# Whole row tiles per core, one-tile causal masks, shared tail products and biases on VectorE in an eight-core attention and expert kernel

## The edit

A core's rows are whole tiles of 128 now (tiles 0 and 2 or 1 and 3 of the sequence), so that only one tile of keys needs a triangular mask; whether the neighbouring tile is later is told by a value in a spare place of the slot. Two head groups share one product for their tails. The biases of queries and keys are added by VectorE, not by a product. The order of all engines is new; the products of zeros are 12 and 3 at the start (before: 12, 1, 2, 2, 2, then 8 ahead of unit 2, and 2, 3 and 8 ahead of unit 5).

```diff
 # order on TensorE (PE_TEXT), start and first units
-spin.12@7 proj.k.ctx0@0 proj.q.0@1 spin.1@2 proj.q.1@2 spin.2@3 v.ctx0@3 spin.2@4 turn_k.ctx0.1@4 turn_k.ctx0.0@5
+spin.12@7 proj.k.ctx0@0 proj.q.0@1 spin.3@2 proj.q.1@2 v.ctx0@3 turn_q.0.0@4 turn_q.0.1@5 turn_k.ctx0.1@6 turn_k.ctx0.0@7
...
 # order on VectorE (DVE_TEXT)
-rest.k.ctx0 low.k.ctx0 rest.q.0 low.q.0 rest.q.1 low.q.1 keep_k_odd.ctx0.1 keep_k_odd.ctx0.0 keep_q.0.0 keep_q.0.1 max.0.2
+sum.k.ctx0 sum.q.0 rest.k.ctx0 rest.q.0 low.k.ctx0 sum.q.1 low.q.0 rest.q.1 low.q.1 keep_q.0.0 keep_q.0.1 keep_k_odd.ctx0.1
...
 # VectorE: the bias, ahead of the split; ScalarE's high part now reads its result in SBUF
+                def add_bias(what, key):
+                    l, n = LAYER[key] if what == "q" else KEY_LAYER[key], wide(what, key)
+                    dve.wait_ge(done["proj"], NTH["proj", what, key])
...
+                    dve.tensor_tensor(rest_of[what, key][:, 0:n].rearrange("p (t d) -> p t d", d=P),
+                                      at_bank("proj", what, key)[:, 0:n].rearrange("p (t d) -> p t d", d=P),
+                                      biases[:, at:at + 1, :].to_broadcast([P, n // P, P]), ALU.add).then_inc(done["sum"], 1)
 # TensorE: projection
-                        pe.matmul(dst[:, t * P:(t + 1) * P], rows_in, weight(l, 1 if what == "k" else 0), start=t == 0, stop=False,
-                                  skip_group_check=True)
-                    last = pe.matmul(dst[:, 0:nt * P].rearrange("p (t d) -> p t d", d=P), one, bias, start=False, stop=True,
-                                     skip_group_check=True)
+                        last = pe.matmul(dst[:, t * P:(t + 1) * P], rows_in, weight(l, 1 if what == "k" else 0), start=True, stop=True)
 # scores_a: causal mask
-                        for end in range(nk, wide_a + 1, nk):
-                            last = pe.matmul(dst[:, end - 2 * P:end], ident16, causal[:, 0:2 * P], start=False, stop=True,
-                                             skip_group_check=True)
+                        own, n = (KEY_TILES[u] - 2) * P, len(heads)
+                        last = pe.matmul(dst[:, 0:wide_a].rearrange("p (h k) -> p h k", k=nk)[:, :, own:own + P], ident16,
+                                         causal[:, 0:P].rearrange("p (o k) -> p o k", o=1).to_broadcast([P, n, P]), start=False, stop=True,
+                                         skip_group_check=True)
 # scores_b: tails, and the mask once per item
-                                last = pe.matmul(dst[:, i * nq:(i + 1) * nq], k_tail[key_sets(u)[0]][:, g, a, :], q_b[u][:, 2 * g + a, :],
-                                                 start=i == 0 and a == 0, stop=a == 1, skip_group_check=True)
+                                last = pe.matmul(dst[SLOT * a:SLOT * (a + 1), i * nq:(i + 1) * nq],
+                                                 k_tail[key_sets(u)[0]][:, 2 * STRIP * pair:2 * STRIP * (pair + 1)], q_b[u][:, pair, :],
+                                                 start=i == 0, stop=True, skip_group_check=True)
...
-                            if LAYER[u] == 1:
-                                end = (i + 1) * n_chunks * nq
-                                last = pe.matmul(dst[:, end - 2 * P:end], ident16, causal[:, 2 * P:], start=False, stop=True,
-                                                 skip_group_check=True)
+                        if LAYER[u] == 1:
+                            n, own = len(item), KEY_TILES[u] - 2
+                            last = pe.matmul(dst[:, 0:n * n_chunks * nq].rearrange("p (h c n) -> p h c n", h=n, c=n_chunks)[:, :, own], ident16,
+                                             causal[:, P:2 * P].rearrange("p (o k) -> p o k", o=1).to_broadcast([P, n, P]), start=False,
+                                             stop=True, skip_group_check=True)
 # times_v: the tail once for two groups (g odd)
-                    for c in range(chunks(u)):
+                    for c in range(max(KEY_TILES[u], 1)):
                         for j in range(GH):
...
+                    for j in range(GH if with_tails else 0):
+                        src = probs_tail[TAIL_SLOT[u, m]][:, j // 2 * nq:(j // 2 + 1) * nq]
+                        last = pe.matmul(dst[strip(j), m * nq:(m + 1) * nq], v_tail[key_sets(u)[0]][:, m, j, :], src, start=False, stop=True,
+                                         skip_group_check=True)
```

More of the change, by code:

```diff
@@ L112 @@
[L112 to L126, removed]
@@ L128 @@
+out.1.1@6 out.1.3@4 h.1.2@2 out.1.0@0 h.1.4@1 share_turn.1@7 h.1.6@3 b2.1@5 h.1.5@2 out.1.4@7 out.1.2@1 out.1.6@5 out.1.7@3
+out.1.5@6
 """
 ACT_TEXT = """
-high.k.ctx0 middle.k.ctx0 high.q.0 middle.q.0 high.q.1 middle.q.1 keep_v.ctx0 keep_k_even.ctx0.1 keep_k_even.ctx0.0
-high.k.ctx2 keep_v.ctx2 middle.k.ctx2 exp.0.0 exp.0.1 exp.0.8 exp.0.3 exp.0.2 exp.0.9 exp.0.5 exp.0.4 exp.0.6 exp.0.7
-keep_o.0 keep_k_even.ctx2.0 exp.1.8 exp.1.1 exp.1.2 keep_back.0 exp.1.3 exp.1.0 exp.1.9 exp.1.4 exp.1.5 exp.1.7 exp.1.6
@@ L134 @@
[L134 to L138, removed]
@@ L139 @@
-keep_back.4 middle.q.5 keep_x.4 gelu.0.5 gelu.0.0 gelu.0.4 gelu.0.6 exp.5.4 exp.5.2 exp.5.0 exp.5.5 exp.5.1 exp.5.3 gelu.0.2
-keep_o.5 gelu.0.7 keep_back.5 gelu.0.1 gelu.0.3 keep_x.5 gelu.1.1 gelu.1.3 gelu.1.0 gelu.1.5 gelu.1.6 gelu.1.7 gelu.1.2
-gelu.1.4
+high.k.ctx0 high.q.0 middle.k.ctx0 middle.q.0 high.q.1 middle.q.1 keep_v.ctx0 keep_k_even.ctx0.1 keep_k_even.ctx0.0 exp.0.1
+exp.0.0 exp.0.8 exp.0.3 exp.0.2 exp.0.4 exp.0.5 exp.0.9 exp.0.7 exp.0.6 keep_v.ctx2 keep_o.0 high.k.ctx2 exp.1.0 exp.1.2
@@ new lines @@
+exp.1.3 keep_back.0 exp.1.1 exp.1.8 exp.1.4 middle.k.ctx2 exp.1.5 exp.1.7 exp.1.9 exp.1.6 keep_k_even.ctx2.0 keep_x.0
+keep_o.1 high.q.2 high.k.self0 middle.q.2 keep_v.self0 middle.k.self0 keep_k_even.ctx2.1 keep_back.1 keep_k_even.self0.0
+keep_k_even.self0.1 keep_x.1 keep_v.self1 high.k.self1 exp.2.0 exp.2.1 middle.k.self1 high.q.3 exp.2.3 exp.2.2 middle.q.3
+keep_k_even.self1.1 keep_k_even.self1.0 exp.2.6 exp.2.4 exp.2.5 exp.2.7 keep_o.2 keep_back.2 exp.3.1 exp.3.2 exp.3.4 exp.3.0
+exp.3.3 exp.3.7 keep_x.2 exp.3.6 exp.3.5 high.q.4 middle.q.4 exp.3.11 exp.3.13 exp.3.8 exp.3.14 exp.3.9 exp.3.10 exp.3.12
@@ L142 @@
+exp.3.15 keep_o.3 exp.4.0 exp.4.1 keep_back.3 exp.4.4 exp.4.2 exp.4.3 exp.4.5 keep_o.4 keep_x.3 high.q.5 keep_back.4
+middle.q.5 keep_x.4 gelu.0.3 gelu.0.6 gelu.0.4 gelu.0.0 exp.5.0 exp.5.4 exp.5.1 exp.5.5 exp.5.2 exp.5.3 gelu.0.2 keep_o.5
+gelu.0.7 keep_back.5 gelu.0.5 gelu.0.1 keep_x.5 gelu.1.7 gelu.1.1 gelu.1.3 gelu.1.0 gelu.1.2 gelu.1.4 gelu.1.6 gelu.1.5
 """
 DVE_TEXT = """
-rest.k.ctx0 low.k.ctx0 rest.q.0 low.q.0 rest.q.1 low.q.1 keep_k_odd.ctx0.1 keep_k_odd.ctx0.0 keep_q.0.0 keep_q.0.1 max.0.2
@@ L146 @@
[L146 to L160, removed]
@@ new lines @@
+max.1.9 max_low.1.0 max.1.12 max.1.10 max.1.14 max_high.1.1 keep_max.1.0 sum.k.ctx2 max_low.1.1 recip.0 normalise.0
+keep_max.1.1 rest.k.ctx2 residual.0 stats.0 low.k.ctx2 z.0 keep_k_odd.ctx2.0 sum.q.2 sum.k.self0 rest.q.2 keep_k_odd.ctx2.1
+rest.k.self0 low.q.2 recip.1 normalise.1 low.k.self0 keep_q.2.0 keep_k_odd.self0.0 residual.1 keep_k_odd.self0.1 stats.1
+max.2.2 max.2.1 z.1 max.2.3 max.2.0 max.2.7 max_high.2.0 max.2.4 max_low.2.0 max.2.5 keep_max.2.0 sum.k.self1 max.2.6
+rest.k.self1 max_high.2.1 sum.q.3 max_low.2.1 low.k.self1 rest.q.3 keep_max.2.1 low.q.3 keep_k_odd.self1.1 keep_k_odd.self1.0
@@ new lines @@
+keep_q.3.0 max.3.11 max.3.1 max.3.0 max.3.2 max.3.7 max.3.4 max.3.3 max.3.6 recip.2 max.3.5 normalise.2 max_high.3.0 max.3.10
+max_low.3.0 max.3.14 keep_max.3.0 residual.2 max.3.15 stats.2 max.3.9 max.3.8 z.2 max.3.13 max.3.12 max_high.3.1 max_low.3.1
+sum.q.4 keep_max.3.1 rest.q.4 low.q.4 keep_q.4.0 max.4.1 max.4.3 max.4.2 max.4.0 max.4.7 max_high.4.0 max.4.5 max_low.4.0
+max.4.4 max.4.6 keep_max.4.0 max_high.4.1 max_low.4.1 recip.3 normalise.3 keep_max.4.1 residual.3 stats.3 z.3 recip.4
+normalise.4 sum.q.5 rest.q.5 low.q.5 residual.4 stats.4 keep_q.5.0 z.4 max.5.2 max.5.5 max.5.7 max.5.0 max.5.3 max.5.4
@@ L162 @@
+max.5.1 max.5.6 max_high.5.0 keep_logits.0 max_low.5.0 max_high.5.1 max_low.5.1 keep_max.5.1 keep_max.5.0 top_two.0 share.0
+keep_share.0 add_b2.0 acc.0.6 acc.0.0 acc.0.4 acc.0.2 recip.5 normalise.5 residual.5 stats.5 acc.0.7 z.5 acc.0.5 acc.0.1
+acc.0.3 stats_out.0 keep_logits.1 last.0 top_two.1 share.1 keep_share.1 add_b2.1 acc.1.1 acc.1.0 acc.1.3 acc.1.4 acc.1.2
+acc.1.6 acc.1.7 acc.1.5 stats_out.1 last.1
 """
 POOL_TEXT = """
-copy_high.k.ctx0 copy_middle.k.ctx0 copy_high.q.0 copy_middle.q.0 copy_high.q.1 tails.ctx0 copy_middle.q.1 zeros.ctx2
@@ L166 @@
[L166 to L169, removed]
+copy_high.q.0 copy_middle.q.0 copy_high.k.ctx0 copy_middle.k.ctx0 copy_middle.q.1 copy_high.q.1 zeros.ctx2 tails.ctx0
@@ L170 @@
+zeros.v_self zeros.self beta x0_bias copy_high.k.ctx2 copy_middle.k.ctx2 root.0 next_rows.0 copy_high.q.2 copy_high.k.self0
```

(103 more changed lines are left out.)

101 lines of the change are left out of this document (48 added, 53 removed).

## The program it belongs to

```
# layer 0: attention on a context of 154 keys, masked; layer 1: causal self-attention, in
# blocks of 256 rows; layer 2: attention on another projection of the context
scores = einsum('bqhd,bkhd->bhqk', x @ Wq + bq, kv @ Wk + bk) / sqrt(8)
a = softmax(where(mask, scores, -inf))
x = layernorm(x + (einsum('bhqk,bkhd->bqhd', a, kv @ Wv + bv).reshape(...) @ Wo + bo)) * g + beta
...
h = gelu(einsum('td,edf->etf', x, w1) + b1)          # 8 experts of 512 hidden numbers
eo = einsum('etf,efd->etd', h, w2) + b2
out = layernorm(x + einsum('etd,te->td', eo, combine)) # combine: 2 of 8, from a softmax router
```

## The kernel as it stood

| | us |
|---|---|
| median of 3 runs | 138.08 |
| runs | 137.67, 138.08, 144.05 |
| profiled execution, its own time | 137.54 |
| span in the profile, slowest core | 135.8 |
| spans of all cores | 132.5 to 135.8 |

### Profiler output for the unedited kernel

One profiled execution on the slowest core, in us unless ns is written; L12 is line 12 of the kernel. 1 busy time (PEld: TensorE's weight loads), 2 busy tenths in 40 slices (PEclk: granted clock), 3 DMA queues, 4 the chain that ended last, 5 costly groups with the idle time before them and its releaser, 6 DMA issues.

```text
span 135.8 us, 3697 instructions; the slowest of 8 cores (132.5 to 135.8 us)
## 1 busy us (share of the span) xinstructions
PE 127.3 (94%) x1390; PEld 97.9 (72%) x1390; DVE 89.3 (66%) x277; ACT 75.5 (56%) x195; POOL 43.3 (32%) x104
## 2 busy tenths in 40 slices
PE   6999998999999999999999999998999999999970
PEld 4757865555746867787567866755998799999960
DVE  6243899999750899978997259437937164571542
ACT  2337308463975652694229591741998846588130
POOL 8692949970022613500003200044142003530001
PEclk9999999999999999999999999999999999999999
DMA  4598899930000000000000000000000000000000
GB/s 124 130 290 140 266 328 317 285 90 0 2 5 0 0 0 0 5 0 5 0 0 5 0 5 2 5 0 0 7 0 0 0 5 0 0 23 1 0 2 19
DMA packets 4805, 6.99 MB, mean 52 GB/s; under 512 B 938, under 2 KB 2483, under 8 KB 4788
## 3 DMA queue, kind: packets, MB, share of 16 engines
q1 hardware_dynamic: 4496, 6.73, 17.7%
q10 hardware_dynamic: 292, 0.03, 0.3%
HBM read 6.63 MB, written 0.13 MB: 50 GB/s over the span
## 4 chain that ended last, share of the span: by engine, by line
PE 63%; issue 13%; DVE 12%; ACT 7%; POOL 2%; POOLq 0%; ACTq 0%; DVEq 0%
PE bank L1098 14%; PE bank L1044 6%; PE bank L1075 6%; PE bank L1154 6%; PE bank L1162 5%; ACT probs L495 4%; PE bank L1178 4%; DVE neg_max L749 4%; PE bank L967 3%; PE bank L953 3%; PE bank L1017 2%; PE bank L1029 2%; PE bank L1079 2%; PE bank L1002 2%; PE bank L1066 1%
## 5 line engine op out<-in xcount | busy, mean ns | idle before, releaser
L749 DVE TENSOR_REDUCE neg_max<-bank 128x2 f32<-128x308 f32 (+2 forms) x72 | 35.2, 542 | 1.6 <-PE bank L1050 1.0
L495 ACT ACTIVATE probs<-bank 128x512 f32<-128x512 f32 x48 | 26.0, 612 | 5.4 <-PE bank L1079 3.1
L648 POOL TENSOR_TENSOR rstd<-var_eps,minus_half 128x1 f32<-128x1 f32 (+1 forms) x6 | 3.6, 603 | 48.9 <-DVE var_eps L813 48.9
L1154 PE MATMUL bank<-x_t,w 128*128 128x128 f32 x128 | 16.1, 278 | 0.0
L1154 PEld LDWEIGHTS bank<-x_t,w 128*128 128x128 f32 x128 | 15.0, 192 | 0.6 <-issue 0.5
L527 ACT ACTIVATE v_self<-bank,cols 128x128 f32<-128x128 f32 x32 | 9.1, 407 | 5.1 <-PE bank L1154 5.1
L1044 PE MATMUL bank<-k_ctx,q_a 128*128 128x308 bf16 x48 | 10.4, 309 | 0.1
L527 ACT ACTIVATE long_q_tok<-bank,cols 128x128 f32<-128x128 f32 x32 | 9.0, 394 | 2.1 <-PE bank L1154 2.1
L1075 PE MATMUL bank<-q_b,k_self 128*128 128x128 bf16 x96 | 9.2, 219 | 0.0
L1178 PE MATMUL bank<-warm 128*128 128x256 bf16 x40 | 8.0, 341 | 1.1 <-DVE warm L686 1.1
L1044 PE MATMUL bank<-k_self,q_a 128*128 128x512 bf16 x24 | 8.6, 380 | 0.2 <-ACT k_self L469 0.2
(11 more groups left out here) (179 smaller groups left out, 260.8 us busy)
## 6 DMA issues: line engine op xcount, KB each, us to landing
w<-in_e_w SPq DMA_DIRECT2D x1, 2048.0 KB, 14.8
rows<-in_rows SPq DMA_DIRECT2D x1, 704.0 KB, 9.4
w<-in_w SPq DMA_DIRECT2D x1, 512.0 KB, 4.6
x<-in_x SPq DMA_DIRECT2D x1, 256.0 KB, 7.3
first<-in_first SPq DMA_DIRECT2D x1, 192.0 KB, 2.5
second<-in_second SPq DMA_DIRECT2D x1, 192.0 KB, 2.6
x_rest<-in_x_rest SPq DMA_DIRECT2D x1, 128.0 KB, 2.4
third<-in_third SPq DMA_DIRECT2D x1, 128.0 KB, 2.3
```

Source lines behind the costliest of these rows:

```text
L495: act.activation(to, at_bank("b", u, n)[:, 0:cols_of], ACT.Exp, scale=SCALE).then_inc(done["exp"], 1)
L749: dve.tensor_reduce(neg_max[u][:, t, heads[0]:heads[-1] + 1], src, AX.X, ALU.max, negate=True)\
L1154: last = pe.matmul(dst[:, c * P:(c + 1) * P], w1[:, e, c * P:(c + 1) * P], x_t[NL][:, P * t:P * (t + 1)], start=True, stop=True)
```

## On the chip

Change in run time: +2.8%.

The changed kernel takes 141.57 us (median of 5 runs, 140.81 to 142.65) against 137.68 us for the kernel before on the same chip: 1.028 times as long (95% interval 1.025 to 1.031). Forecast were 131.0 us. Ratios here leave disturbed executions out, so they can differ from the ratio of two medians.

A forecast was written before the change was run, and what follows sets the result against it. TensorE was taken to bound most of the kernel, VectorE the stretch between layers 0 and 1. The terms -2.5 - 2 + 0.5 - 2 - 1.2 gave -7.2 us, so about 131 us, range 127.5 to 135.5.

The forecast's parts named there:

- Start: Projections at the start: three bias products of 1.15 us and five fillers go, VectorE's split lengthens 1.5 us; net -2.5 us.
- Layer 0: Products with the values in layer 0: half the tail matmuls disappear, 1.0 us for each of two units, -2 us.
- Layer change: Between layers 0 and 1: four more VectorE adds (about 1.2 us), subtractions reading SBUF instead of PSUM; net +0.5 us.
- Layer 1, masks of half the columns and small savings: 60 to 90 us: 64 masks halve, -3.4 us, partly lost to VectorE waits and ScalarE's exponentials; -2 us.
- Units 4 and 5: Last two units: 0.28 us saved in each of four groups of tails, plus two small bias products; -1.2 us.
- The other side: 25 fewer fillers leave gaps, TensorE runs slow about 8 us; 7 us given back at start and layer change, near 138 us.

## Review

### Why the prediction was wrong

The change was forecast to bring 138.08 us down to about 131 us; it took 141.57 us. The main cause of the measured outcome is a collision that the new order made: GpSimd's memset of 3.51 us was running when VectorE had to cast the first row maxima from one SBUF tile to another. The cast took 3.05 us instead of 0.20 us, TensorE had nothing to do meanwhile (0.01 of 2 us busy from 20 to 22 us), and then ran to 29 us at a granted clock of 0.50, its lower level of 1.2 GHz. With that one memset cut into four, and nothing else, the kernel went from 1.028 to 1.001 times the time before (1.011 by the medians). Two more causes lie beside it: a 128 KB load that the change put at the start, without which a kernel with the memset in parts took 3.6 us less, and a low clock from 94 to 100 us, worth 1.5 us alone. The Trainium skill, SBUF — State Buffer, section "Who interferes with whom", says that a cast in a two-port mode and a GpSimd instruction exclude each other for the whole instruction, while a VectorE instruction that uses its own ports alone isn't held. The trace agrees with that rule: the SBUF cast was held to the end of the memset, a copy out of PSUM under the same memset in the kernel before took its usual 0.68 us, and on one core, in another run, where the cast began 0.12 us ahead of the memset, it took 0.20 us. Which mode the cast ran in, the trace doesn't show.

The slowest core's trace is 3.2 us longer than before, where 7.2 us less were forecast. Of these 10.4 us, 2.6 lie in the start, 4.0 in the first unit of layer 0 and 3.1 in units 4 and 5.

- *Start: three bias products of 1.15 us and small fillers go, VectorE's adds lengthen the split, net -2.5 us.* This step failed: nothing was saved. The first row maximum began at 16.09 us instead of 15.96 us. The products went, but VectorE needs the biases in every partition, so a load of 1 KB became one of 128 KB, issued in the first two microseconds. The forecast put its cost at nothing. It landed after 5.5 us and held up the second input block (2.6 to 5.0 us). Issued behind that block, it held up the next one, and the kernel took 143.7 us. With the load left out, on top of the memset in parts and the 13 fillers, the kernel took 133.53 us instead of 137.12 us, and the transposes of the first query tile began 2.6 us sooner (8.81 us) on the slowest core than in the changed kernel. The forecast of the start read engines only, and no row of DMA or GpSimd. It also counted five small fillers (products of zeros) where four go, 15 of 19 being left, and its own terms add up to nearly -3 us.
- *Layer 0: half of the tail products go, -1 us for each of two units.* This step failed for unit 0, by the collision, which the forecast had nowhere: from its first maximum to its output it took 19.79 us instead of 16.79 us, 3.00 us more, with TensorE idle for 2.69 us in one wait behind the held cast. The saving itself was there: with the memset in four parts, the five cores whose clock stayed full took 15.5 to 15.6 us for this (16.6 to 16.8 before), 1.0 to 1.1 us less. Unit 1 gained 0.81 us.
- *Layer change: +0.5 us.* Measured +0.73 us; VectorE stayed the busy engine there (14.19 of 15 us).
- *Layer 1, masks of half the columns and small savings: -2 us.* Measured -1.63 us (units 2 and 3).
- *Units 4 and 5: -1.2 us.* Unit 4 gave -0.56 us. From there to unit 5's rows 2.44 us were lost, since TensorE had less to do while it waited (0.81 of 2 us busy, 1.62 before) and the clock was at its lower level from 94 to 100 us. With 13 products of zeros put back there it stayed full and the stretch took 25.83 us, as before (25.85): even at the full clock nothing was saved in it. The Trainium skill, TensorE: Matmul & The Clock Gate, section "What's actually happening", puts it so: "the default state is throttled, and activity releases the throttle"; the trace agrees, as the clock fell behind 2 us with 0.01 us of work (20 to 22 us) and behind 2 us with 0.81 us (92 to 94 us).
- *The other side: a clock let down by the missing fillers, near 138 us.* No way to more than 138 us was priced, and over 2% slower was given 5%. (The early clock of 1.00 that the forecast cites stands in the strip of the page before; its own rows show 45 to 90 us only.) The low clock came, but the missing fillers that were named for it are the smaller part. The kernel before without 25 of its 40 fillers took 1.005 times its time. In the changed kernel the stalled cast and the sparse stretch ahead of unit 5 made the waits longer.

The work removed was worth about what the forecast said from layer 0 to layer 1. With the memset cut in parts, the 13 fillers back and the early biases not loaded, the kernel runs at 133.53 us, 2.5 us from the forecast, but it leaves two biases out, so this isn't the time of a whole kernel.
